# Two cross-attention layers and two feed-forwards on one core: the attentions' first weights are looked at, scaled and split inside the normalization

## The chip, the cores and the metric

The kernel runs on one core of a Trainium2 chip as one program. The metric is the time of one execution in microseconds on the device; the median of three runs is 2303.86 (2298.23 to 2304.62).

## The reference, cut to what matters

The input x is 2048 rows of 512 (8 batches of 256 tokens), the context 2048 rows of 256. Each of the two layers is an attention and a feed-forward, each added to x after a normalization of x without gain (mean and variance over 512). Layer 0's attention:

```python
q = (hidden_states @ Wq).reshape(B, Sq, H, D)            # 16 heads of 128
k = (encoder_hidden_states @ Wk).reshape(B, Skv, H, D)
v = (encoder_hidden_states @ Wv).reshape(B, Skv, H, D)
q = rmsnorm(q, gq)
k = rmsnorm(k, gk)
scores = jnp.einsum('bqhd,bkhd->bhqk', q, k) * scale
attn = jax.nn.softmax(scores, axis=-1)
out = jnp.einsum('bhqk,bkhd->bqhd', attn, v)
return out.reshape(B, Sq, H * D) @ Wo
```

Its feed-forward quantizes weights to three values and activations to 8 bits: silu(gate) * val, then out. Layer 1's attention has 16 heads of queries and 8 of keys and values, no rmsnorm, and a mask over the context; its feed-forward takes its weights from a table of 16 values by index.

## The kernel before, in words

The program is a row of stages, and each is a block in which the five engines run their own lists of instructions, ordered by semaphores; a barrier of all engines lies between two blocks. The stages: `load_inputs` (L108: context and x come in, the context is scaled and split into two float16 halves), then for layer 0 `normalize_all` (L182), the attention block (L413) and `ffn0` (L1399, in two blocks: weights, then tokens), for layer 1 `normalize_all`, the attention block, and `ffn1` (L1905).

Every exact product is three float16 matmuls of upper and lower halves (`exact_product`, L70). So float32 weights must be split: `look` (L341) takes the largest magnitude of a piece of 512 columns on VectorE; `dve_mat_tops` (L845) reduces these to one value for each of the four matrices; SP writes them to HBM (`sp_row`, L852) and reads them back broadcast over the partitions (`sp_tops`, L857); `prepare_step` (L864) turns them into powers of two; `split_hi` (L685) writes the upper half on ScalarE, `split_lo` (L919) the rest on VectorE. A group is four heads: 12 pieces in layer 0 (4 query, 2 key, 2 value, 4 output), 10 in layer 1 (4, 1, 1, 4). The first projections wait for the query and key pieces, the value projection for the value's.

`normalize_all` works in four groups of four tiles of 128 tokens. VectorE takes the statistics of a group, two groups ahead; GpSimd makes root and shift from them; ScalarE centers a tile into `xn`; TensorE transposes it into one of four PSUM banks; ScalarE writes the upper half of the bank to `xT`, VectorE the lower half (`low`, L240), which frees the bank. From the second group on ScalarE centers tile t and writes the upper half of tile t-4 in turn (L284). SP loads the first group's weights at its start (`prefetch`, L347), and VectorE looks at them ahead of the lower halves of the last group (L252); in layer 0 the statistics wait for x (L228).

The attention block then runs 32 steps (4 groups of 8 batches). Ahead of its loops stands the first step's work: on VectorE `dve_mat_tops`, in layer 1 the mask (`dve_mask`, L834), nine `prepare_step`s and the `split_lo`s (L1311), on ScalarE the `split_hi`s (L1280), on SP `sp_row` and `sp_tops` (L1173), on TensorE the first projections behind a wait for the split weights (L1264). Later groups' weights are loaded, looked at and split inside the loops.

The buffer `stage` holds a group's float32 weights. In layer 0 it also takes the first three pieces of the feed-forward's weights at the end of the attention. `Scope` gives out memory and semaphores; where `zero_semaphores` (L64) is called, SP clears the scope's semaphores at its end.

## Time and profile before

| | |
|---|---|
| median of 3 runs | 2303.86 us |
| profiled execution, own time | 2299.98 us |
| its span | 2298.2 us |
| mean granted TensorE clock | 0.954 |
| TensorE busy | 2019.1 us (88%) |
| VectorE busy | 1551.0 us (67%) |
| ScalarE busy | 1135.5 us (49%) |
| GpSimd busy | 766.3 us (33%) |

The span is from the first to the last instruction; the own time of the execution has some 2 us around it. A timeline row gives the start and duration of a run of like instructions (x12 are twelve), and in brackets how long the engine had been idle and what released it. A line such as L75 is that of a helper, so the tile's name says what is computed. An engine's share of busy time is a mean over stages; the wait in front of the first work of a stage is read from the timeline.

### The profile page before, as it was taken

The numbers are of one execution on the slowest core, as the hardware profiler recorded it, in microseconds if no ns is written. First come the engines' busy times: TensorE is split into PE (matmuls) and PEld (weight loads), VectorE is DVE, ScalarE is ACT, GpSimd is POOL, SyncE is SP. The second block draws the span as 40 slices with busy tenths as digits, with TensorE's granted clock in tenths as the row PEclk, the third lists the DMA queues.
The fourth block names the chain that finished last, engine by engine and source line by source line (L and its number), as shares of the span: only waits on it lengthen the run. The fifth ranks groups of instructions, "written<-read, shape, count | busy, mean of one in ns | idle before, by whom it ended". The sixth has DMA issues, their size and how long they took to land. (4 is left out here: it accounts for less than half of the span.)

```text
span 2298.2 us, 46725 instructions
## 1 busy us (share of the span) xinstructions
PE 2019.1 (88%) x11878; PEld 1164.2 (51%) x11878; DVE 1551.0 (67%) x3602; ACT 1135.5 (49%) x2356; POOL 766.3 (33%) x1398
## 2 busy tenths in 40 slices
PE   2599999999999943999479999999997887999999
PEld 2355555555555521444256666666674543444444
DVE  6587778778777767999668778687665887212211
ACT  4456556655655546777444435344442677211211
POOL 1346555555645533565123333333332001000000
PEclk9799999999999976999689999999999997999999
DMA  4334533443334361000132333322222541000000
GB/s 164 92 64 75 119 69 73 101 92 69 72 82 112 68 197 41 0 0 0 55 83 61 102 61 88 70 61 55 60 59 52 141 109 39 1 19 16 3 18 18
DMA packets 367975, 152.94 MB, mean 67 GB/s; under 512 B 341824, under 2 KB 343872, under 8 KB 366336
## 3 DMA queue, kind: packets, MB, share of 16 engines
q1 hardware_dynamic: 367728, 151.73, 27.8%
q8 instruction: 45, 0.74, 0.1%
q14 instruction: 58, 0.48, 0.1%
q10 hardware_dynamic: 144, 0.00, 0.0%
HBM read 63.58 MB, written 4.21 MB: 29 GB/s over the span
## 5 line engine op out<-in xcount | busy, mean ns | idle before, releaser
L616 ACT ACTIVATE l0x_probs<-l0x_score,l0x_bias,l0x_gain_q 128x256 f32<-128x256 f32 x256 | 142.2, 565 | 212.8 <-DVE l0x_bias L763 212.2
L616 ACT ACTIVATE l1x_probs<-l1x_masked,l1x_bias 128x256 f32<-128x256 f32 x256 | 127.7, 499 | 153.2 <-DVE l1x_halves L798 87.9
L75 PE MATMUL l1x_proj<-l_xT,l1x_W 128*128 (+1 forms) x1536 | 180.9, 274 | 22.5 <-DVE l1x_W L921 21.7
L75 PE MATMUL l0x_proj<-l0x_W,all_cT 128*128 (+1 forms) x768 | 178.1, 382 | 24.6 <-DVE l0x_W L921 24.6
L75 PEld LDWEIGHTS l1x_proj<-l_xT,l1x_W 128*128 (+1 forms) x1536 | 150.6, 98 | 56.2 <-DVE l1x_W L921 22.0
L75 PE MATMUL l0x_out<-l0x_W,l0x_oT 128*128 (+1 forms) x768 | 177.7, 382 | 0.0
L1054 POOL TENSOR_SCALAR l1x_recip_up<-l1x_recip,l1x_mask_now 128x2 f32<-128x2 f32 x128 | 47.0, 367 | 377.3 <-DVE l1x_recip L779 281.3
L75 PE MATMUL l1x_out<-l1x_W,l1x_oT 128*128 (+1 forms) x768 | 171.0, 379 | 0.0
L75 PE MATMUL l0x_proj<-l0x_W,l_xT 128*128 (+1 forms) x768 | 171.0, 379 | 0.0
L798 DVE SCALAR_TENSOR_TENSOR l0x_halves<-l0x_probs,l0x_recip_up,l0x_halves 128x256 f16<-128x256 f32 x256 | 112.9, 482 | 51.8 <-POOL l0x_halves L1059 49.4
L2072 PE MATMUL f1w_sums<-f1w_hot,f1w_spread 128*128 128x344 f16 (+1 forms) x688 | 124.8, 333 | 23.6 <-DVE f1w_hot L2055 23.4
L1081 POOL TENSOR_TENSOR l0x_root<-l0x_variance,all_minus_half 128x4 f32<-128x4 f32 x128 | 135.6, 1060 | 10.7
L798 DVE SCALAR_TENSOR_TENSOR l1x_halves<-l1x_probs,l1x_recip_up,l1x_halves 128x256 f16<-128x256 f32 x256 | 115.9, 494 | 30.8 <-POOL l1x_halves L1059 30.1
L1059 POOL TENSOR_SCALAR l1x_halves<-l1x_probs,l1x_recip_up 128x256 f16<-128x256 f32 x256 | 125.9, 505 | 25.8 <-POOL l1x_recip_up L1054 25.8
L771 DVE CUSTOM_DVE_ANT_0 l1x_masked<-l1x_score,l1x_mask_now,l1x_coef_now 128x256 f32<-128x256 f32 x256 | 111.0, 479 | 28.5 <-PE l1x_score L75 26.8
L2148 DVE SCALAR_TENSOR_TENSOR f_hid<-f_up,f_fac,f_silu 128x512 f32<-128x512 f32 x44 | 33.0, 751 | 143.3 <-PE f_up L75 143.3
L1059 POOL TENSOR_SCALAR l0x_halves<-l0x_probs,l0x_recip_up 128x256 f16<-128x256 f32 x256 | 120.1, 483 | 25.7 <-POOL l0x_recip_up L1054 25.7
L75 PEld LDWEIGHTS l0x_proj<-l0x_W,all_cT 128*128 (+1 forms) x768 | 75.5, 98 | 103.9 <-DVE l0x_W L921 24.9
L2055 DVE TENSOR_SCALAR f1w_hot<-f1w_idx,f1w_entry 128x512 f16<-128x512 f16 (+1 forms) x304 | 111.3, 441 | 23.4 <-ACT f1w_idx L1992 21.2
L75 PE MATMUL l0x_score<-l0x_kT,l0x_qT 128*128 128x256 f16 x768 | 96.0, 275 | 34.2 <-DMA l0x_kT<-l0x_k_halves 32.8
L75 PE MATMUL f_gate<-f_xT,f_gu 128*128 (+1 forms) x528 | 123.7, 385 | 2.2 <-PEq L187 2.2
L1054 POOL TENSOR_SCALAR l0x_recip_up<-l0x_recip 128x2 f32<-128x2 f32 x128 | 26.6, 208 | 288.1 <-DVE l0x_recip L779 228.4
(248 smaller groups left out, 4401.4 us busy)
## 6 DMA issues: line engine op xcount, KB each, us to landing
f1w_idx<-in_gu_idxT SPq DMA_DIRECT2D x32, 344.0 KB, 4.5
l_stage<-in_wq SPq DMA_DIRECT2D x8, 1024.0 KB, 5.2
l_stage<-in_wo SPq DMA_DIRECT2D x8, 1024.0 KB, 8.2
f1w_idx<-in_down_idxT SPq DMA_DIRECT2D x42, 128.0 KB, 2.6
all_x<-in_x SPq DMA_DIRECT2D x4, 1024.0 KB, 13.5
f0w_late<-in_out_wT SPq DMA_DIRECT2D x4, 1024.0 KB, 11.1
out_x<-all_x SPq DMA_DIRECT2D x16, 256.0 KB, 2.0
l_stage<-in_gate_wT SPq DMA_DIRECT2D x3, 1024.0 KB, 5.2
```

The source lines that it names most:

```text
L75: mm = pe.matmul(out, lhs(a, k), rhs(b, k), start=first and n == 0, stop=last and n == len(passes) - 1)
L616: ins = nc.scalar.activation(probs[:, h % 2, qt, :], src, ACT.Exp, bias=bias[:, h, qt:qt + 1], scale=gain_q[:, qt, h:h + 1] if rms else -1 ...
L771: ins = nc.vector.tensor_tensor_reduce(masked[:, h % 2, qt, :], score_ps[h % 2][:, qt, :], mask_now[:, 0:S], coef_now[:, 0:1], 3.0e38, ALU ...
L798: ins = nc.vector.scalar_tensor_tensor(out=halves[:, h % 2, LO, qt, :], in0=probs[:, h % 2, qt, :], scalar=recip_up[:, h, qt:qt + 1], in1= ...
L1054: nc.gpsimd.tensor_scalar(recip_up[:, h, :], recip[:, h, :], PROB_UP if rms else mask_now[:, S:S + 1], 1.0, ALU.mult, ALU.mult).then_inc(s ...
L1059: ins = nc.gpsimd.tensor_scalar(halves[:, h % 2, HI, qt, :], probs[:, h % 2, qt, :], recip_up[:, h, qt:qt + 1], 1.0, ALU.mult, ALU.mult)
L1081: nc.gpsimd.tensor_tensor(root[:, n, :], variance[:, n, :], g.minus_half[:, 0:HG], ALU.pow).then_inc(s_root, 1)
L2055: nc.vector.tensor_scalar(hot[:, j, 0:cols], idx16[:, half, 0:cols], entry[:, j:j + 1], None, ALU.is_equal).then_inc(s_hot, 1)
L2072: mm = nc.tensor.matmul(sums[half][:, n, 0:width], spread[:, j, :, :].rearrange("p a c -> p (a c)"), hot[:, j, n * width:(n + 1) * width], ...
L2148: nc.vector.scalar_tensor_tensor(out=hid[:, f % 2, :], in0=up_ps[f % 2][:, :], scalar=fac[:, 3:4], in1=silu[:, f % 2, :], op0=ALU.mult, op ...
```

## The change

The weights' loading becomes a function (`load_weights`) outside the attention, and `stage` with its semaphores lives in a scope around both layers. Layer 0's first weights are issued in `load_inputs`, between the context and x. Layer 1's are issued by SP in the feed-forward of layer 0, behind its bias loads. `normalize_all` takes more hooks: the looks, the small maxima and in layer 1 the mask come first in layer 0 (ahead of all statistics) and behind the first two groups' statistics in layer 1; SP writes and reads back the maxima within that block; the nine preparing steps stand ahead of VectorE's lower halves of the first group; ScalarE splits the query and key pieces (6 in layer 0, 5 in layer 1) between the third and the fourth group, VectorE takes their remainders behind its lower halves of the second group. In the attention block only the other pieces are left: in layer 0 behind the first two squares on ScalarE, in layer 1 ahead of the first query halves. The first block of the feed-forward now clears its semaphores at its end. The memory and functions of the attention that move behind the normalization in the text are otherwise the same and left out here; the moved functions `look`, `dve_mat_tops`, `sp_row`, `sp_tops`, `prepare_step`, `dve_mask`, `split_hi` and `split_lo` are unchanged.

```diff
@@ -105,7 +105,7 @@
 
 
 
-def load_inputs(nc, io, g, x_arrived):
+def load_inputs(nc, io, g, x_arrived, stage, s_stage):
 
 
     with Scope(nc, "load") as s:
@@ -124,6 +124,7 @@
         def _(sp):
             for k in range(KC):
                 sp.dma_start(ctx32[:, k, :], io["ctxT"][k * P:(k + 1) * P, :]).then_inc(s_ctx[k], 16)
+            load_weights(sp, io, 0, stage, s_stage, 0)
             for n in range(4):
                 sp.dma_start(g.x[:, 4 * n:4 * n + 4, :],
                              io["x"].rearrange("(t p) d -> p t d", p=P)[:, 4 * n:4 * n + 4, :]).then_inc(x_arrived[n], 16)
@@ -179,7 +180,8 @@
 
 
 
-def normalize_all(nc, g, xT, stage, prefetch=None, measure=None, arrived=None):
+def normalize_all(nc, g, xT, stage, prefetch=None, measure=None, arrived=None, prepare=None, weights_high=None,
+                  weights_low=None):
 
 
 
@@ -244,14 +246,20 @@
                                                    in1=columns(HI, t), op0=ALU.mult, op1=ALU.subtract).then_inc(s_lo, 1)
 
             last = NT // G - 1
+            if measure and arrived:
+                measure(dve)
             statistics(0)
             statistics(1)
+            if measure and not arrived:
+                measure(dve)
             for i in range(last + 1):
                 if i + 2 <= last:
                     statistics(i + 2)
-                if i == last and measure:
-                    measure(dve)
+                if i == 0 and prepare:
+                    prepare(dve)
                 low(i)
+                if i == 1 and weights_low:
+                    weights_low(dve)
             dve.wait_ge(s_lo, G + NT)
 
         @block.tensor
@@ -289,11 +297,36 @@
                     nc.scalar.activation(xn[:, t % G, :], g.x[:, t, :], ACT.Identity, bias=shift[:, t:t + 1],
                                          scale=rstd[:, t:t + 1]).then_inc(s_xn, 1)
                     nc.scalar.activation(columns(HI, t - G), bank[t % G][:, :, :], ACT.Copy, scale=X_UP).then_inc(s_hi, 1)
+                if i == 2 and weights_high:
+                    weights_high(act)
             high(NT // G - 1)
 
 
 
-def attention(nc, io, g, layer, xT, stage, x_arrived=None, last_load=None):
+def layout(layer):
+
+    KV = HG if layer == 0 else HG // 2
+    WK = KV * P
+    pieces = [KD, KC * WK // 512, KC * WK // 512, HG]
+    return KV, WK, pieces, [sum(pieces[:n]) for n in range(5)]
+
+
+def load_weights(sp, io, layer, stage, s_stage, group, which=(0, 1, 2, 3)):
+
+    KV, WK, pieces, starts = layout(layer)
+    wq, wk, wv, wo = io["wq"][layer], io["wk"][layer], io["wv"][layer], io["wo"][layer]
+    for m, (w, width) in enumerate(((wq, HG * P), (wk, WK), (wv, WK))):
+        if m in which:
+            rows = KD if m == 0 else KC
+            sp.dma_start(stage[:, starts[m] * 512:starts[m + 1] * 512].rearrange("p (k c) -> p k c", k=rows),
+                         w.rearrange("(k p) n -> p k n", p=P)[:, :, ds(group * width, width)]).then_inc(s_stage, 16)
+    if 3 in which:
+        sp.dma_start(stage[:, starts[3] * 512:starts[4] * 512].rearrange("p (k c) -> p k c", k=HG),
+                     wo.rearrange("(h p) n -> p h n", p=P)[:, ds(group * HG, HG), :]).then_inc(s_stage, 16)
+
+
+
+def attention(nc, io, g, layer, xT, stage, s_stage, x_arrived=None, last_load=None):
 
 
 
...
+        def prefetch(sp):
+            if not rms:
+                load_mask(sp)
+            sp_row(sp, 0)
+            sp_tops(sp, 0)
+
+        def measure(dve):
+            for n in range(NP):
+                look(dve, 0, n)
+            dve_mat_tops(dve, 0)
+            if not rms:
+                dve_mask(dve)
+
+        def prepare(dve):
+            for step in range(PREP_STEPS):
+                prepare_step(dve, 0, 0, step)
+
+        def high(act):
+            for n in range(starts[2]):
+                split_hi(act, 0, 0, n)
+
+        def low(dve):
+            for n in range(starts[2]):
+                split_lo(dve, 0, 0, n, n + 1)
+
+        normalize_all(nc, g, xT, f"l{layer}n", prefetch, measure, x_arrived, prepare, high, low)
...
@@ -1170,8 +1214,6 @@
 
         @block.sync
         def _(sp):
-            sp_row(sp, 0)
-            sp_tops(sp, 0)
             if rms:
                 def keys(a):
                     for tt in range(ST):
@@ -1280,14 +1322,13 @@
         @block.scalar
         def _(act):
             prime(act, "act")
-            for n in range(starts[3]):
+            if rms:
+                act_square(act, 1, 0)
+                act_square(act, 1, 1)
+            for n in range(starts[2], NP):
                 split_hi(act, 0, 0, n)
             if rms:
-                act_square(act, 1, 0)
-            for n in range(starts[3], NP):
-                split_hi(act, 0, 0, n)
-            if rms:
-                for n in range(1, 4):
+                for n in range(2, 4):
                     act_square(act, 1, n)
                 act_k(act, 1, 0)
                 act_v(act, 1, 0)
@@ -1311,28 +1352,26 @@
         @block.vector
         def _(dve):
             prime(dve, "dve")
-            dve_mat_tops(dve, 0)
-            if not rms:
-                dve_mask(dve)
-            for step in range(PREP_STEPS):
-                prepare_step(dve, 0, 0, step)
-            for n in range(starts[3]):
-                split_lo(dve, 0, 0, n, n + 1)
-
             if rms:
-                for n in range(4):
-                    dve_sum(dve, 1, n)
-                    split_lo(dve, 0, 0, starts[3] + n, starts[3] + n + 1)
+                dve_sum(dve, 1, 0)
+                dve_sum(dve, 1, 1)
+                for n in range(starts[2], starts[3]):
+                    split_lo(dve, 0, 0, n, n + 1)
+                for n in range(2):
+                    split_lo(dve, 0, 0, starts[3] + 2 * n, starts[3] + 2 * n + 1)
+                    split_lo(dve, 0, 0, starts[3] + 2 * n + 1, starts[3] + 2 * n + 2)
+                    dve_sum(dve, 1, 2 + n)
                 dve_k(dve, 1, 0)
                 dve_v(dve, 1, 0)
                 dve_k(dve, 1, 1)
                 dve_v(dve, 1, 1)
             for n in range(QKL):
                 if not rms:
-                    split_lo(dve, 0, 0, starts[3] + n, starts[3] + n + 1)
+                    split_lo(dve, 0, 0, starts[2] + n, starts[2] + n + 1)
                 dve_qk(dve, 1, n)
             if not rms:
-                split_lo(dve, 0, 0, starts[3] + QKL, NP)
+                for n in range(starts[2] + QKL, NP):
+                    split_lo(dve, 0, 0, n, n + 1)
                 dve_v(dve, 1, 0)
             for h in range(2):
                 dve_bias(dve, 1, h)
@@ -1396,7 +1435,7 @@
                  src[:, (n % 4) * rows:(n % 4 + 1) * rows, :]).then_inc(loaded, 16)
 
 
-def ffn0(nc, io, g, early, s_load):
+def ffn0(nc, io, g, early, s_load, stage, s_stage):
 
 
 
@@ -1414,6 +1453,7 @@
             total = q.ps("total", [P, 4])
             s_ones, s_part_act, s_part_dve, s_part1, s_sum, s_dve, s_bound, s_inside, s_rounded, s_w = (
                 q.sem(n) for n in ("ones", "part_act", "part_dve", "part1", "sum", "dve", "bound", "inside", "rounded", "w"))
+            q.zero_semaphores()
             block = q.enter_context(nc.Block())
 
             BY_DVE = (4, 5, 7, 10)
@@ -1558,6 +1598,7 @@
             for n, name in enumerate(("gate_b", "val_b")):
                 sp.dma_start(bias[n], io[name].rearrange("(a n) -> a n", a=1).broadcast_to([P, F0])).then_inc(s_bias, 16)
             sp.dma_start(obias[:, :], io["out_b"].rearrange("(a n) -> a n", a=1).broadcast_to([P, D])).then_inc(s_bias, 16)
+            load_weights(sp, io, 1, stage, s_stage, 0)
             sp.wait_ge(s_bias, 48)
 
         def counts(t, c):
@@ -2186,21 +2227,25 @@
     with Scope(nc, "all") as s:
         g = Shared(s)
         x_arrived = [s.sem(f"x{n}") for n in range(4)]
-        load_inputs(nc, io, g, x_arrived)
-        with Scope(nc, "l0") as q:
-
-            memory = [q.sb("stage", [P, EARLY[0] * F0]), q.sb("xT", [P, EARLY[1] * F0])]
-            early = [m[:, n * F0:(n + 1) * F0] for m, count in zip(memory, EARLY) for n in range(count)]
-            s_load = [q.sem(f"load{n}") for n in range(12)]
-
-            def last_load(sp, n):
-                load_piece(sp, io, n, early[n], s_load[n])
-
-            xT = memory[1][:, :].bitcast(F16).rearrange("p (a k t) -> p a k t", a=2, k=KD)
-            attention(nc, io, g, 0, xT, memory[0], x_arrived, last_load)
-            ffn0(nc, io, g, early, s_load)
-        with Scope(nc, "l1") as q:
-            attention(nc, io, g, 1, q.sb("xT", [P, 2, KD, T], F16), q.sb("stage", [P, 10 * 512]))
+        with Scope(nc, "mid") as mid:
+            s_stage = [mid.sem(f"stage{layer}") for layer in range(2)]
+            stage = mid.sb("stage", [P, EARLY[0] * F0])
+            mid.zero_semaphores()
+            load_inputs(nc, io, g, x_arrived, stage, s_stage[0])
+            with Scope(nc, "l0") as q:
+
+                memory = [stage, q.sb("xT", [P, EARLY[1] * F0])]
+                early = [m[:, n * F0:(n + 1) * F0] for m, count in zip(memory, EARLY) for n in range(count)]
+                s_load = [q.sem(f"load{n}") for n in range(12)]
+
+                def last_load(sp, n):
+                    load_piece(sp, io, n, early[n], s_load[n])
+
+                xT = memory[1][:, :].bitcast(F16).rearrange("p (a k t) -> p a k t", a=2, k=KD)
+                attention(nc, io, g, 0, xT, stage, s_stage[0], x_arrived, last_load)
+                ffn0(nc, io, g, early, s_load, stage, s_stage[1])
+            with Scope(nc, "l1") as q:
+                attention(nc, io, g, 1, q.sb("xT", [P, 2, KD, T], F16), stage, s_stage[1])
         ffn1(nc, io, g)
 
 
```

## Rows read from the trace of the kernel before

**Rows 1.** Page, 40 slices of the span: TensorE's granted clock in tenths.
```profile
PEclk9799999999999976999689999999999997999999
```

**Rows 2.** Timeline, layer 0's start: start us, duration us, engine, line, operation, count, [idle before].
```profile
1.66 6.73 SPq L128 DMA_DIRECT2D all_x<-in_x  x4
...
20.69 1.29 DVE L233 BATCH_NORM_STATS2 l0n_stats<-all_x 128x6 f32<-128x512 f32 x2 [0.62 <-PEq L111]
...
23.43 1.27 DVE L233 BATCH_NORM_STATS2 l0n_stats<-all_x 128x6 f32<-128x512 f32 x2
...
28.20 0.25 POOL L214 TENSOR_SCALAR l0n_rstd<-l0n_mean_var 128x4 f32<-128x4 f32 x1 [16.10 <-DVE l0n_mean_var L236]
...
30.27 2.93 ACT L275 ACTIVATE l0n_xn<-all_x,l0n_shift,l0n_rstd 128x512 f32<-128x512 f32 x4 [13.17 <-POOL l0n_shift L221]
...
33.11 0.80 ACT L289 ACTIVATE l0n_xn<-all_x,l0n_shift,l0n_rstd 128x512 f32<-128x512 f32 x1
...
34.29 0.80 ACT L289 ACTIVATE l0n_xn<-all_x,l0n_shift,l0n_rstd 128x512 f32<-128x512 f32 x1
...
48.97 7.20 DVE L344 TENSOR_REDUCE l0x_tops<-l_stage 128x1 f32<-128x512 f32 x12
...
56.08 2.47 DVE L243 SCALAR_TENSOR_TENSOR l_xT<-l0n_bank,l_xT 128x512 f16<-128x512 f32 x4
...
60.02 0.34 DVE L849 TENSOR_REDUCE l0x_mat_tops<-l0x_tops 128x1 f32<-128x4 f32 x4 [1.46 <-DVE l_xT L243]
...
66.21 1.05 DVE L876 TENSOR_REDUCE l0x_top<-l0x_all_tops 128x4 f32<-128x512 f32 x1 [5.85 <-DMA l0x_all_tops<-tops]
...
69.27 0.20 DVE L911 TENSOR_SCALAR l0x_factor<-l0x_factor 128x1 f32<-128x1 f32 x1
...
69.59 5.01 ACT L691 ACTIVATE l0x_W<-l_stage,l0x_piece_scale 128x512 f16<-128x512 f32 x8 [19.14 <-DVE l0x_factor L911]
...
70.35 5.39 DVE L921 SCALAR_TENSOR_TENSOR l0x_W<-l_stage,l0x_piece_scale,l0x_W 128x512 f16<-128x512 f32 x8 [0.88 <-ACT l0x_W L691]
...
74.47 4.52 PE L75 MATMUL l0x_proj<-l0x_W,all_cT 128*128 128x512 f16 x12 [24.64 <-DVE l0x_W L921]
...
84.69 0.59 ACT L630 ACTIVATE l0x_natural<-l0x_proj 128x512 f32<-128x512 f32 x1
```

**Rows 3.** Timeline, layer 1's start, same columns.
```profile
1107.64 1.29 DVE L233 BATCH_NORM_STATS2 l1n_stats<-all_x 128x6 f32<-128x512 f32 x2 [0.62 <-PEq L1403]
...
1131.26 6.01 DVE L344 TENSOR_REDUCE l1x_tops<-l_stage 128x1 f32<-128x512 f32 x10
...
1137.19 2.47 DVE L243 SCALAR_TENSOR_TENSOR l_xT<-l1n_bank,l_xT 128x512 f16<-128x512 f32 x4
...
1141.39 1.22 DVE L838 TENSOR_SCALAR l1x_mask_add<-l1x_mask 128x2048 f32<-128x2048 uint8 x1
...
1144.83 0.17 DVE L841 TENSOR_SCALAR l1x_mask_add<-l1x_any_valid 128x8 f32<-128x8 f32 x1
...
1146.98 1.05 DVE L876 TENSOR_REDUCE l1x_top<-l1x_all_tops 128x4 f32<-128x512 f32 x1 [1.98 <-DMA l1x_all_tops<-tops]
...
1150.01 0.15 DVE L916 TENSOR_SCALAR l1x_factor<-l1x_factor 128x1 f32<-128x1 f32 x1
...
1153.84 4.16 PE L75 MATMUL l1x_proj<-l_xT,l1x_W 128*128 128x256 f16 x24 [21.72 <-DVE l1x_W L921]
```

**Rows 4.** Stretches: length, busy per engine (instructions), clock, DMA share, GB/s.
```profile
6.00:9.00 3.00, 0.00 (x0) 0.00 (x0) 2.41 (x3) 0.00 (x0) 0.00 (x0) 1.00 0.95 365
...
897.00:900.00 3.00, 1.42 (x6) 0.63 (x7) 0.72 (x2) 1.77 (x3) 1.62 (x4) 0.50 0.18 68
...
920.00:1085.00 165.00, 160.39 (x910) 75.61 (x908) 153.03 (x336) 126.62 (x174) 97.77 (x106) 1.00 0.00 0
```

**Rows 5.** DMA queues, 1155 to 1750 us: packets, MB, share of 16 engines.
```profile
q8 instruction: 27, 0.44, 0.3%
q14 instruction: 20, 0.16, 0.1%
```

228 lines of the change are left out of this document (106 added, 122 removed).

## The prediction

> **What bounds the kernel now.** I read the page first: TensorE's granted clock is near full in all but a few of the 40 slices [rows 1], so it seldom stands. The dips are where one stage hands over to the next, so I read the timeline there. In layer 0 TensorE waits 24.64 us for the first two-part weights before its first projection at 74.47 [rows 2]; in layer 1 it waits 21.72 us, until 1153.84 [rows 3]. Nothing else fills these two gaps. Inside them stands a serial chain: the looks at the weights on VectorE (7.20 us in layer 0, 6.01 in layer 1), the last group of the normalization, the maxima written out and read back by two DMAs, the scale computation, and the first splits on ScalarE and VectorE. Everything behind is a chain of stages with barriers between them, so a stage that begins earlier moves the end by as much, unless its own beginning gets longer.
>
> **Prices.** From [rows 2]: a look is 7.20/12 = 0.60; statistics of four tiles 23.43 - 20.69 = 2.74; root and shift on GpSimd 30.27 - 28.20 = 2.07; ScalarE's pair (center one tile, write the upper half of another) 34.29 - 33.11 = 1.18, so 4.7 for a group; a lower half 2.47/4 = 0.62; tops written and read back 66.21 - 60.36 = 5.85; scales 66.21 to 69.47 = 3.3; a split on ScalarE 5.01/8 = 0.63, on VectorE 5.39/8 = 0.67.
>
> **Layer 0, replayed in the new order.** The weights' four DMAs (3.1 MB) now go between the context (2.1 MB) and x (4.2 MB). At the 365 GB/s of the early flood [rows 4] the weights are in about 14 us after the start of the flow, near 17, and x near 28; now, by the same rate, x is in near 19. SP must issue 8 large transfers; the four of x took 6.73 us, to 8.39, because the queue was full [rows 2]. Holding the same backlog, the last issue ends 3.1 MB / 0.37 = 8.4 us later, at 16.8, before VectorE ends the load stage (it starts the next at 20.69). So:
> - VectorE: 12 looks and four small maxima 20.7 to 28.3; statistics of groups 0, 1 and 2 to 31.0, 33.8, 36.5; the tops are back at 28.3 + 5.85 = 34.2, so the scales follow at once, to 39.8; lower halves of group 0 to 42.3; statistics of group 3 to 45.0.
> - ScalarE: group 0 can be centered when its shift is there, at 31.0 + 2.1 = 33.1. Now that is 30.27, though the statistics end at 23.5: GpSimd begins only at 28.20, whatever holds it. Taking that as a fixed moment, the 7.6 us put in front delay this step by 2.8 only. Center group 0 to 36.0, group 1 to 40.7. Group 2 needs a bank of group 0 read and refilled: 39.8 + 0.7 + 0.8 = 41.3, to 46.0. Then 6 splits (3.8) to 49.8, group 3 to 54.6, last upper halves behind the transposes to about 56.8.
> - VectorE: lower halves of group 1 to 47.5, 6 split remainders to 51.5, groups 2 and 3 behind ScalarE, end 57.5. Now this point is 56.08 + 2.47 = 58.55.
> - Barrier and priming: VectorE needs 1.47 now (58.55 to 60.02), of which 10 semaphore additions; TensorE has 5. I take 1.0: first projection at 58.5 instead of 74.47, **16.0 us earlier**.
>
> Behind that point six splits are left. They stand between the second and third squares on ScalarE. Projections 0 and 1 end 4.5 us after the start (now 4.52 for their 12 matmuls), the second square and copy at 5.6, six splits at 9.4, the last two squares and copies at 11.7. Now the last copy ends at 85.28, which is 10.8 after the start [rows 2]. The keys' split waits in ScalarE's order behind it, so the first scores come **0.9 later**. Projection 4 waits for two more split remainders, ready by 8, and TensorE reaches it at 9.5: hidden. Bounds of this give-back: 0, if the keys were late anyway, and 3.8 (all six splits bare). Layer 0: -15.1.
>
> **Layer 1.** Its weights are issued by SP behind the three bias loads in the feed-forward. Between 920 and 1085 the DMA share there is 0.00, and the biases take until about 898 [rows 4], so 2.6 MB (7 us) lie beside compute. Four issues on a queue with nothing behind them: 0. The ten semaphores cleared between the two blocks of the feed-forward are at most 0.7 us of SP in front of the bias loads; these need to be there only by the first use of a projection, 10 us later: 0, at worst 0.7.
> - VectorE from 1107.64: statistics 0 and 1 to 1113.2, ten looks to 1119.2, maxima to 1119.5, the mask (1141.39 to 1145.00 now, 3.6) to 1123.1, statistics 2 to 1125.9, scales (1146.98 to 1150.16 now, 3.2; tops back at 1125.3) to 1129.1, lower halves 0 to 1131.6, statistics 3 to 1134.3 [rows 3].
> - ScalarE: groups 0 and 1 to about 1120 as now; group 2 waits for the first lower half and the transposes behind it, 1130.6: this is the price, ten microseconds. To 1135.3; 5 splits to 1138.5; group 3 to 1143.2; last halves 1145.7. VectorE ends 1146.4 (now 1139.66). First projection at 1147.4 instead of 1153.84: **-6.4**.
> - After it, five splits lie beside the first projection (4.16 us on TensorE [rows 3]): hidden. Two remainders instead of one stand before the value's remainder and the first bias on VectorE: **+0.7**. Worst, all five bare: +3.1. Layer 1: -5.7.
>
> The reason that layer 1 gains so much less: there the looks, the mask and the scales all stand in front of VectorE's first lower half, and in the present order that half comes at 9 us after the stage's start. What is removed is only the wait for the tops, the splits and the barrier's place in front of them.
>
> **Sum.** -15.1 - 5.7 = -20.8. The profiled execution took 2299.98 (span 2298.2), which gives 2279.2. The median of the runs, 2303.86, is 3.9 above it, and I state the forecast against that: 2283.
>
> **TensorE's clock.** The feed-forward's first projections show what a stand costs: granted clock 0.50 in 897 to 900 [rows 4], the lower of its two levels, 1.2 GHz, after TensorE had stood. Layer 0's first 12 matmuls (4.52 us) come after such a stand too. With the transposes ending 2 us before the first projection TensorE may keep its clock: at most half of the 4.52, so 2.3 us gained in layer 0. The other way, layer 0's transposes have longer pauses and may run slower, by the same order. I take 0.
>
> **Rivals.**
> 1. Give-back: the remaining splits lie bare in both layers. The sum loses 3.8 - 0.9 and 3.1 - 0.7, so -15.5: 2288. For it: ScalarE is in order, and squares and query halves stand behind the splits. Against: TensorE has 11 us of projections in layer 0 to cover. Chance 0.14.
> 2. The load stage's end: if SP's backlog is smaller in transfers than in bytes, SP holds the barrier until the last x transfer can be queued, about 2.8 us before x is all in (28 - 2.8 = 25), 4.5 us late: -16.3, 2288. For it: an issue of 6.73 us for four. Against: the same backlog argument leaves 3.3 us of slack. Chance 0.1.
> 3. More gain, 2277: the clock stays up and GpSimd's late start at 28.20 was caused by the weights' flood behind it, so nothing else moves. Chance 0.08.
> 4. Nothing measurable: normalization in both layers stretches by the whole of what is moved (ScalarE's 11 splits 6.9, looks 13.2), as if no cover existed. The replay finds free time on both engines, so 0.03; 2301.
> 5. Slower: code. The loops of both attentions (32 steps each) are the same code at other addresses. Instruction transfers in layer 1's attention are only 27 and 20 packets on their two queues, of all engines together [rows 5], less than two for each step, so the loops mostly stay resident. If a loop straddled differently and an engine on the path fetched in every step, each at the 2 us or so that a small transfer takes to land (tops 5.85 for two), 64 steps cost 128 us, and 2410 would result; at only a third of a microsecond a step (20.8/64) the gain is gone, and at 0.6 it is 2300 + 21 = 2321. Chance 0.04.
> The Trainium skill bears on this rival ("Runtime: NRT & Kernel Launch", Instruction fetch mechanics): a taken branch whose target lies outside the two pages held forces a fetch before going on. By that rule a changed layout could cost in each step; the packets counted above speak for loops that fit, and no row shows a stall of that kind.
>
> **Chances and range.** The forecast itself holds 0.61, with 2278 to 2288 around it for the unknown barrier and clock terms and for the spread of the runs. About 0.3% (6.9 us) is what a measurement of this kernel can tell from no change. Faster by more: forecast, rivals 1, 2, 3, together about 0.92, taken 0.91; within: 0.05; slower: 0.04. The range 2274 to 2293 leaves out rivals 4 and 5 and the tails.
>
> **What would show it.** Right: the first layer-0 projection at 57 to 61 and layer 1's about 38 to 41 us after that stage's first statistics (46.2 now); no wait of TensorE for the first weights' remainder; the looks at 20.7 in layer 0; the four loads of layer 1 between 877 and 890; the steps of the loops as long as now. Wrong: looks in layer 0 that start at 23 or later (rival 2), the last copy of the first squares ending more than 13 us behind the first projection (rival 1), more instruction packets in the attentions (rival 5), or ScalarE's group 2 in layer 0 starting well after 42.

## Result: 21 us less, and the profile after

The changed kernel takes 2281.88 us (median of 6 runs, 2277.80 to 2291.04), the kernel before 2302.66 (6 runs, 2298.23 to 2304.62): 0.9916 of it, interval 0.9904 to 0.9928, and the medians differ by 20.8 us. The ratio, which the intervals belong to, makes it 19.3 us (16.6 to 22.1). A second series of six gave 2283.10 and 0.9908 (0.9892 to 0.9924), 20.1 us by the medians. The forecast was 2283, within 2274 to 2293.

The profiled execution of the changed kernel is its longest, 2291.04 us (span 2289.2). So its stages are read below beside a second profile of the same kernel (after_again, 2284.29), and no single difference of 1 to 3 us in it is taken for an effect of the change before that one shows it too.

The timeline of layer 0's start, changed kernel (start us, duration us, engine, line, operation, tiles, count, [idle before <- what ended it]); it answers to [rows 2]:

```profile
3.65 0.96 SPq L324 DMA_DIRECT2D mid_stage<-in_wo  x1
4.65 11.68 SPq L129 DMA_DIRECT2D all_x<-in_x  x4
...
12.30 0.38 POOL L151 PARTITION_ALL_REDUCE load_gall<-load_top  x1 [10.16 <-issue]
...
21.26 7.21 DVE L366 TENSOR_REDUCE l0x_tops<-mid_stage 128x1 f32<-128x512 f32 x12 [0.62 <-PEq L111]
...
31.68 0.26 POOL L216 TENSOR_SCALAR l0n_rstd<-l0n_mean_var 128x4 f32<-128x4 f32 x1 [19.00 <-DVE l0n_mean_var L240]
...
33.76 0.81 ACT L283 ACTIVATE l0n_xn<-all_x,l0n_shift,l0n_rstd 128x512 f32<-128x512 f32 x1 [16.08 <-POOL l0n_shift L223]
...
36.95 1.05 DVE L439 TENSOR_REDUCE l0x_top<-l0x_all_tops 128x4 f32<-128x512 f32 x1
...
42.16 0.81 ACT L297 ACTIVATE l0n_xn<-all_x,l0n_shift,l0n_rstd 128x512 f32<-128x512 f32 x1 [0.72 <-PE l0n_bank L274]
...
46.90 3.79 ACT L404 ACTIVATE l0x_W<-mid_stage,l0x_piece_scale 128x512 f16<-128x512 f32 x6
47.66 4.06 DVE L493 SCALAR_TENSOR_TENSOR l0x_W<-mid_stage,l0x_piece_scale,l0x_W 128x512 f16<-128x512 f32 x6
...
55.47 3.28 DVE L245 SCALAR_TENSOR_TENSOR l_xT<-l0n_bank,l_xT 128x512 f16<-128x512 f32 x5 [0.50 <-ACT l_xT L299]
...
60.18 4.98 PE L75 MATMUL l0x_proj<-l0x_W,all_cT 128*128 128x512 f16 x12 [2.79 <-DVEq L1196]
...
70.18 2.75 PE L75 MATMUL l0x_proj<-l0x_W,all_cT 128*128 128x512 f16 x12
...
78.86 2.72 PE L75 MATMUL l0x_score<-l0x_kT,l0x_qT 128*128 128x256 f16 x12 [5.05 <-DMA l0x_kT<-l0x_k_halves]
```

Read it from the bottom: TensorE's stand in front of the first projection is 2.79 us where it was 24.64, and that projection starts at 60.18 instead of 74.47. The maxima's read (the row at 36.95) has no idle time in front of it, where it had 5.85: the trip through memory now lies beside the statistics. The first six splits stand between 46.90 and 51.7, inside the normalization. (The row at 55.47 ends at 58.75: VectorE's last lower half.)

Layer 1's start, same view; it answers to [rows 3]:

```profile
883.98 0.51 SPq L321 DMA_DIRECT2D mid_stage<-in_wv  x1
...
1097.92 1.29 DVE L235 BATCH_NORM_STATS2 l1n_stats<-all_x 128x6 f32<-128x512 f32 x2 [0.62 <-PEq L1442]
...
1103.37 5.99 DVE L366 TENSOR_REDUCE l1x_tops<-mid_stage 128x1 f32<-128x512 f32 x10
...
1109.65 1.22 DVE L486 TENSOR_SCALAR l1x_mask_add<-l1x_mask 128x2048 f32<-128x2048 uint8 x1
...
1115.90 1.01 DVE L439 TENSOR_REDUCE l1x_top<-l1x_all_tops 128x4 f32<-128x512 f32 x1
1118.98 2.47 DVE L245 SCALAR_TENSOR_TENSOR l_xT<-l1n_bank,l_xT 128x512 f16<-128x512 f32 x4
...
1120.99 0.81 ACT L297 ACTIVATE l1n_xn<-all_x,l1n_shift,l1n_rstd 128x512 f32<-128x512 f32 x1 [10.47 <-PE l1n_bank L274]
...
1133.68 3.28 DVE L245 SCALAR_TENSOR_TENSOR l_xT<-l1n_bank,l_xT 128x512 f16<-128x512 f32 x5 [0.49 <-ACT l_xT L299]
...
1138.39 5.18 PE L75 MATMUL l1x_proj<-l_xT,l1x_W 128*128 128x256 f16 x24 [2.78 <-DVEq L1196]
```

From the first statistics to the first projection it is 40.5 us, where it was 46.2. VectorE is busy for 36.9 of the 39.0 us from the first statistics to its last lower half; ScalarE stands for 10.47 us in front of its group 2.

Where the time of the whole execution went, from the first and last starts of marker instructions (us; worked out from the traces, one profiled execution each; "step" is from the mark above to this one, and "last output" is VectorE's last update of x in the attention):

```
                            before   after  after_again  l0_only  l1_only
first projection, layer 0     74.5    60.2     59.5       59.4     74.4
first score, layer 0          92.0    78.9     77.4       78.0     92.2
step to last output, layer 0 747.5   751.1    748.0      748.9    749.0
step to layer 1's statistics 268.1   267.9    267.4      267.4    267.6
step to its first score       55.4    50.7     50.5       56.6     50.6
step to its last output      609.9   616.4    613.5      610.9    609.8
step to the end              525.2   524.2    525.7      523.2    523.5
span                        2298.2  2289.2   2282.5     2285.0   2292.6
```

Both gains are in their own stages in every profile that has them: 13.1 to 14.6 us in front of layer 0's first score, 5.7 at layer 1's first projection and 4.7 to 5.0 at its first score. Most of the rest of the spread is in the two rows of the attentions' loops. That is what the experiments had to explain: "after" gave back 3.6 and 6.5 us there.

### The profile page after: what moved, and what is told of

Same layout as the page of the kernel before. It is cut to its first block and busy times, and to the rows that moved or that the text cites. A ratio compares the mean times of both kernels' runs of the same rounds, so it can differ in the third digit from the quotient of the medians.

```text
span 2289.2 us, 46705 instructions
## 1 busy us (share of the span) xinstructions
PE 2019.0 (88%) x11848; PEld 1164.0 (51%) x11878; DVE 1550.4 (68%) x3602; ACT 1135.6 (50%) x2356; POOL 768.0 (34%) x1398
## 3 DMA queue, kind: packets, MB, share of 16 engines
HBM read 63.58 MB, written 4.21 MB: 30 GB/s over the span
## 5 line engine op out<-in xcount | busy, mean ns | idle before, releaser
L933 DVE SCALAR_TENSOR_TENSOR l0x_halves<-l0x_probs,l0x_recip_up,l0x_halves 128x256 f16<-128x256 f32 x256 | 112.9, 482 | 51.7 <-POOL l0x_halves L1103 49.2
L75 PE MATMUL l0x_score<-l0x_kT,l0x_qT 128*128 128x256 f16 x768 | 97.2, 277 | 38.9 <-DMA l0x_kT<-l0x_k_halves 37.5
L1103 POOL TENSOR_SCALAR l0x_halves<-l0x_probs,l0x_recip_up 128x256 f16<-128x256 f32 x256 | 120.1, 482 | 25.7 <-POOL l0x_recip_up L1098 25.7
L75 PEld LDWEIGHTS l0x_proj<-l0x_W,l_xT 128*128 (+1 forms) x768 | 75.1, 98 | 90.7 <-issue 0.2
```

Of the source, the lines that this page charges most:

```text
L75: mm = pe.matmul(out, lhs(a, k), rhs(b, k), start=first and n == 0, stop=last and n == len(passes) - 1)
L933: ins = nc.vector.scalar_tensor_tensor(out=halves[:, h % 2, LO, qt, :], in0=probs[:, h % 2, qt, :], scalar=recip_up[:, h, qt:qt + 1], in1= ...
L1103: ins = nc.gpsimd.tensor_scalar(halves[:, h % 2, HI, qt, :], probs[:, h % 2, qt, :], recip_up[:, h, qt:qt + 1], 1.0, ALU.mult, ALU.mult)
```

## Experiments

All ratios are to the kernel before, timed in the same series on the same chip; each of the four series ran on another chip. Its own medians in them were 2303.16, 2308.90, 2305.32 and 2307.57 us; the intervals hold the spread within a series, not this one between them. Code below is cut to the lines that matter.

### One layer at a time, and the changed kernel again

after_again has no edit.

> The changed kernel once more, for a profile of a typical execution. Theory: its time is again 0.9916 of the kernel before (20 to 21 us less), the first projection of layer 0 again at about 60.2 and that of layer 1 about 40.5 us after that stage's first statistics; and the 3.6 us (layer 0) and 5.7 us (layer 1) that the two attentions' loops lost in the profile of after against the profile of before are the spread of executions and will not be there in the same places. Rival: the loops lose these microseconds in each execution, through the new addresses of the code or of the buffers, and the time is still 0.9916 only because stages elsewhere gained what was not seen.

Measured: 0.9908 (0.9892 to 0.9924). First projections at 59.51 and 40.5 us behind layer 1's first statistics. The loops again: 748.0 and 613.5. So layer 0's excess is mostly gone and half of layer 1's stays. Most of layer 0's 3.6 us stood in the first step of its loop (from one batch's update of x to the next), 26.58 us long in "after" for 23.64 in the kernel before, with the granted clock at 0.94 in it. That isn't the change's: the step is 26.25 us in l1_only, which has the old layer 0, and 24.76 here. What stays of layer 1's excess is in one step, the 8th, which is read further down.

l0_only: only layer 0 takes the new order; layer 1's loads, looks, scales and splits are as before, while the moved memory and the cleared semaphores stay.

> Layer 0 as in the changed kernel (weights loaded in front of x, looks, scales and six splits inside the normalization), layer 1 as in the kernel before. Theory: the two gains are independent and add up, and layer 0 holds about 14 us of them (the first scores came 13.1 us earlier in the profile): 0.9940 of the kernel before, 2288 to 2290. Rival: layer 1 brings nothing in the end, since its attention gave 5.7 us back in the profile: then layer 0 holds it all, 0.9916, 2282.

Measured: 2289.24, 0.9938 (0.9924 to 0.9952), 14 us less: the theory's figure.

l1_only: the same the other way round.

> Layer 0 as in the kernel before, layer 1 as in the changed kernel (weights loaded in the feed-forward, looks, scales and five splits inside the normalization). Theory: stage start to first projection 40.5 us instead of 46.2, and 5 to 6 us less in all: 0.9977 of the kernel before. Rival: the gain is given back behind the first projection (five splits beside it, and the first bias on VectorE 12.4 instead of 10.75 us behind it): 0 to 4 us less, 0.9985 to 1.0000.

Measured: 2301.10 (12 runs), 0.9993 (0.9981 to 1.0005), only 1.6 us less, although its trace has the whole 4.9 us in front of the first score and no loss in layer 1's loop (609.8). By its time the rival, by its trace the theory. But the profiled execution is the fastest of the twelve, 2294.43, 6.7 us under their median; what the others lost is in no trace. The last run below takes it up and doesn't settle it.

l1_weights_late:

```
-            load_weights(sp, io, 1, stage, s_stage, 0)      # in the feed-forward
...
+                load(sp, 0)                                 # in layer 1's normalization, ahead of the mask's load
```

> The changed kernel with the loads of layer 1's first weights put back from the feed-forward to the start of layer 1's normalization, ahead of the mask's load; the looks stay where the change put them. Theory: 2.6 MB need 7 us at the 365 GB/s of the early flood and about 2 us more to the first byte, so the looks start near 10 us after the stage's start instead of 5.6, VectorE stands for four of them, and since VectorE is busy for nearly all of this stage, all of it is lost: about +4 us, 0.9934 of the kernel before. Rival: the wait is filled, as ScalarE has 10 us of idle time in this stage: 0.9916, no difference from the changed kernel.

Measured: 0.9929 (0.9912 to 0.9946), 4.3 us above after_again in the same series; the intervals of the two overlap, so the trace decides. Layer 1's looks in its timeline:

```profile
1103.38 6.03 DVE L366 TENSOR_REDUCE l1x_tops<-mid_stage 128x1 f32<-128x512 f32 x10 [3.84 <-DMA mid_stage<-in_wo]
...
1138.44 4.96 PE L75 MATMUL l1x_proj<-l_xT,l1x_W 128*128 128x256 f16 x24 [2.78 <-DVEq L1197]
```

The looks wait 3.84 us for the last weights, and the first projection comes 44.4 us behind the first statistics instead of 40.5: all 4 us arrive there, none of it is absorbed. The load in the feed-forward is worth 4 of layer 1's 5.7 us at the first projection; without it the new order gains 1.8. (The two profiled spans are alike all the same, 2282.3 and 2282.5, since the loop of layer 1 takes 610.4 us here and 613.5 in after_again.)

### What bounds the normalization now

low_first (the effect of the edit; in the run it stands behind a flag):

```
                 if i + 2 <= last:
                     statistics(i + 2)
-                if i == 0 and prepare:
-                    prepare(dve)
                 low(i)
+                if i == 0 and prepare:
+                    prepare(dve)
```

> The changed kernel, but in both layers VectorE writes the lower halves of group 0 ahead of the scale computation instead of behind it. It tells which engine bounds the normalization now. Theory: VectorE does (looks, statistics, lower halves, mask, scales and split remainders add up to 35.5 of its 37.5 us in layer 0 and 37 of 39 in layer 1), so ScalarE's 10.5 us of idle time in front of its group 2 in layer 1 costs little: ScalarE's group 2 starts about 4 us sooner in layer 1, and the first projection only 1 to 2 us sooner (38.5 to 39.5 us behind the first statistics, now 40.5); in layer 0, where the upper halves of group 0 are not ready in time, 0 to +1 us. In all 0.990 to 0.992 of the kernel before. Rival: the ten microseconds of ScalarE were the price of the change in layer 1, as the prediction had it, and all of the 4 us come off the first projection of layer 1.

Measured: 0.9907 (0.9888 to 0.9926). In layer 1 ScalarE's group 2 starts 20.2 us behind the first statistics instead of 23.1, 2.9 us sooner (the theory had 4), and the first projection 39.2 instead of 40.5: 1.3 us. The theory, and against the prediction's sentence that ScalarE's ten idle microseconds are "the price".

l1_mask_low: the same edit in layer 1 only, and

```
             dve_mat_tops(dve, 0)
-            if not rms:
-                dve_mask(dve)
...
             prime(dve, "dve")
+            if not rms:
+                dve_mask(dve)
```

> The changed kernel, layer 0 untouched; in layer 1 the mask's three operations (3.6 us of VectorE) go out of the normalization to the start of the attention's block, beside the first projection, and group 0's lower halves stand ahead of the scales. Theory: VectorE bounds this normalization, so the first projection comes by the mask's 3.6 us and 1 to 2 us of the order earlier: 35.5 to 36.5 us behind the first statistics (now 40.5), and VectorE is free enough behind it that the first scores' bias keeps its 10.8 to 12.4 us: 0.989 of the kernel before. Rival: the mask pushes the query's and key's remainders and the first bias back by its own 3.6 us, and only the 1 to 2 us of the order are left: 0.991.

Measured: 2279.57, 0.9884 (0.9862 to 0.9906), the lowest time and ratio of this study. Layer 1's start in its timeline:

```profile
1115.14 0.81 ACT L299 ACTIVATE l1n_xn<-all_x,l1n_shift,l1n_rstd 128x512 f32<-128x512 f32 x1 [4.01 <-POOL l1n_shift L223]
...
1133.79 4.27 PE L75 MATMUL l1x_proj<-l_xT,l1x_W 128*128 128x256 f16 x24 [3.05 <-DVEq L1197]
1134.19 1.23 DVE L488 TENSOR_SCALAR l1x_mask_add<-l1x_mask 128x2048 f32<-128x2048 uint8 x1 [1.83 <-DVE l_xT L245]
...
1137.89 1.47 PE L75 MATMUL l1x_proj<-all_cT,l1x_W 128*128 128x256 f16 x12
```

The first statistics are at 1098.54 here, so the first projection comes 35.3 us behind them. The mask's work now starts beside that projection, and the second one follows it without a gap: the first score is 44.6 us behind the first statistics, where it was 50.7 in "after" (of these 6.1 us 0.9 are the first projection's own length, 4.27 for 5.18, on which more below). The mask is hidden entirely there.

VectorE's busy time shows why. From the first statistics to its last lower half, in "after", low_first and l1_mask_low (columns: length, then busy time of TensorE, its weight loads, VectorE, ScalarE, GpSimd with their instructions, granted clock, DMA share, GB/s):

```profile
1097.92:1136.96 39.04, 14.43 (x64) 11.55 (x64) 36.87 (x84) 22.39 (x37) 6.88 (x16) 0.56 0.05 14
1096.11:1133.83 37.72, 14.28 (x64) 12.93 (x64) 36.78 (x84) 22.84 (x37) 6.87 (x16) 0.56 0.05 14
1098.54:1132.36 33.82, 13.38 (x64) 11.50 (x64) 33.00 (x81) 22.83 (x37) 6.87 (x16) 0.60 0.05 16
```

VectorE was the bound. The order took 1.2 us out of its idle time (2.2 to 0.9) and the stage 1.3; the mask's three operations took 3.8 us out of its busy time and the stage 3.9.

### The give-back in layer 0, and the barrier

wo_later: ScalarE and VectorE split the output weights (4 of the 6 pieces left) behind the query's halves, and VectorE's list of semaphores to raise begins with `(s_v_lo, NV)`.

> The changed kernel with two edits that the trace keeps apart. In layer 0 four of the six splits left behind the first projection (the output weights') go behind the query's halves, so that two of 0.63 us stand between the second and the third square. In both layers VectorE raises the semaphore that TensorE's first projection waits for first among its ten. Theory of the splits: the third and fourth squares wait for TensorE's own 36 matmuls and not for the splits, so nothing is given back by them, and first projection to first score stays at 17.9 to 18.7 us. Rival: the six splits push the copies back, as the prediction's 0.9 us had it, and the stretch falls to about 17.5 or below. Theory of the semaphore: the step from VectorE's last lower half to the first projection, 1.4 us, shortens by the two or three additions ahead of it now, 0.1 to 0.2 us in each layer; rival: not at all, since the barrier sets it. Together 0.990 to 0.992 of the kernel before.

Measured: 0.9915 (0.9896 to 0.9933). TensorE in its timeline:

```profile
59.97 4.82 PE L75 MATMUL l0x_proj<-l0x_W,all_cT 128*128 128x512 f16 x12 [2.79 <-DVEq L1196]
...
69.81 2.75 PE L75 MATMUL l0x_proj<-l0x_W,all_cT 128*128 128x512 f16 x12
...
77.53 2.44 PE L75 MATMUL l0x_score<-l0x_kT,l0x_qT 128*128 128x256 f16 x12 [4.09 <-DMA l0x_kT<-l0x_k_halves]
```

From the last group of projections to the first score it is 7.72 us, 8.68 in "after" (70.18 to 78.86) and 8.66 in after_again: the rival holds, the splits do push the keys back, by 0.95. In the three profiles with the old layer 0 this stretch is 7.92 to 8.04, and 8.31 to 8.80 in those with the new one and the splits in their place, so the change itself gives back some 0.6 there. The semaphore's place does nothing: from the end of the last lower half (58.53) to the projection is 1.44 us, 1.43 in "after".

But wo_later loses more behind the first score than it gains in front of it. The next group's weights can be loaded only when these four pieces have been split, so SP issues them 2.9 us later than in after_again (75.27 there), and their transfers push back those of the probabilities (issued from 83.96 on):

```profile
78.13 0.40 SPq L321 DMA_DIRECT2D mid_stage<-in_wq  x1
...
100.00 1.48 PE L75 MATMUL l0x_out<-l0x_probsT,l0x_v 128*128 128x256 f16 x12 [2.49 <-DMA l0x_probsT<-l0x_halves]
```

The transposing transfers of the probabilities take 5.8 us (median of three in this stretch) from issue to landing, 3.1 in after_again, and from the first score to the first update of x it is 27.1 us, 24.4 to 24.9 in the twelve profiles without this edit. So 0.95 us are won and 2.3 to 2.7 lost.

### GpSimd's fixed moment

l0_stats_first: in layer 0 too `statistics(0)`, `statistics(1)` ahead of `measure(dve)`, and the lower halves ahead of the scales.

> The changed kernel with layer 0's normalization in layer 1's order: statistics of groups 0 and 1, then the looks, and the lower halves of group 0 ahead of the scales. The weights are still loaded in front of x. It shows whether GpSimd's first operation of this stage, at 28.20 in the kernel before though the statistics had ended at 23.5, is held by a fixed moment. Theory: it is not bound to the order of VectorE's work and comes at 27 to 29 again, although the first statistics end near 24, and the first projection comes 0 to 2 us earlier than in the changed kernel (58 to 60). Rival: the late start belonged to the kernel before (its weights' loads were being issued and moved just then), and GpSimd starts near 24.5.

Measured: 0.9909 (0.9892 to 0.9926); first projection at 59.11. GpSimd's timeline:

```profile
11.85 0.38 POOL L151 PARTITION_ALL_REDUCE load_gall<-load_top  x1 [9.72 <-DVE load_top L163]
28.65 0.25 POOL L216 TENSOR_SCALAR l0n_rstd<-l0n_mean_var 128x4 f32<-128x4 f32 x1 [16.42 <-issue]
```

The statistics start at 20.8 (20.7 in the kernel before), their first group ends near 24, and GpSimd still starts at 28.65 with "issue" as the end of its idle time, that is, waiting for nothing that the profile shows. It was 28.20 in the kernel before. The rival (the loads issued just then) is out, since here they were issued 20 us earlier. It comes 16.4 us behind the end of the partition maximum's row here and 16.1 in the kernel before [rows 2], where the maximum's row is

```profile
11.72 0.38 POOL L150 PARTITION_ALL_REDUCE load_gall<-load_top  x1 [9.59 <-DVE load_top L162]
```

Whether that operation holds GpSimd for so long, or something else does until this moment, isn't told apart, since the maximum stands at nearly the same time in both.

### The loops: stands of VectorE at the borders of groups

Of the steps from one batch's residual update to the next, 31 in each loop, most agree within 0.6 us in all profiles. Those that don't are, in layer 0, the 1st, 4th, 8th, 16th and last, and in layer 1 the 2nd, 8th, 10th, 16th, 18th and last; the 8th and 16th are those at the border between two groups of heads (so is the 24th, which agrees within 0.3 us). Layer 1's 8th is 23.94 us in "after" and 23.91 in after_again, 20.84 in the kernel before, 21.34 in l0_only, 20.90 in l1_only. VectorE in this step, "after":

```profile
1317.35 1.02 DVE L933 SCALAR_TENSOR_TENSOR l1x_halves<-l1x_probs,l1x_recip_up,l1x_halves 128x256 f16<-128x256 f32 x2 [1.85 <-POOL l1x_halves L1103]
1322.13 0.69 DVE L952 SCALAR_TENSOR_TENSOR l1x_qT<-l1x_proj,l1x_qT 128x512 f32 x1 [3.76 <-ACT l1x_qT L812]
```

The same in l1_only:

```profile
1327.34 1.02 DVE L950 SCALAR_TENSOR_TENSOR l1x_halves<-l1x_probs,l1x_recip_up,l1x_halves 128x256 f16<-128x256 f32 x2 [1.58 <-POOL l1x_halves L1120]
1330.98 0.69 DVE L969 SCALAR_TENSOR_TENSOR l1x_qT<-l1x_proj,l1x_qT 128x512 f32 x1 [2.62 <-issue]
```

VectorE stands for 2.62 or 3.76 us between two instructions in the border's body. The releaser that the row of "after" names is a chance neighbour: ScalarE had finished the upper half that this instruction reads 5.4 us earlier. TensorE waits for the key's lower half behind it, 1.17 us in l1_only and 2.57 in "after", and in "after" its clock falls. The middle two quarters of this step in "after" (columns as above):

```profile
1318.90:1324.89 5.99, 3.42 (x29) 2.59 (x27) 2.48 (x4) 0.96 (x2) 0.00 (x0) 0.95 0.36 48
1324.89:1330.88 5.99, 5.99 (x38) 3.95 (x37) 2.79 (x11) 3.05 (x10) 0.82 (x3) 0.77 0.00 0
```

In l1_only all four quarters are at 1.00. So the step is 3 us longer with 1.1 us more of VectorE's stand. The clock's part of it can be read in two kernels with the same stand of TensorE: 2.46 us in after_again and 2.48 in pad128 (below). In the 6 us behind it, after_again first:

```profile
1317.82:1323.82 6.00, 6.00 (x33) 3.59 (x34) 2.89 (x12) 1.96 (x6) 0.00 (x0) 0.72 0.00 0
1320.36:1326.36 6.00, 6.00 (x45) 4.30 (x46) 4.15 (x17) 3.15 (x10) 1.20 (x3) 1.00 0.00 0
```

TensorE runs 33 matmuls in the one and 45 in the other, and the step is 23.91 and 22.64: the lower clock costs some 1.3 us (one profile each). The length of the stand alone doesn't say whether the clock falls. At these borders it stayed at 1.00 behind stands of 2.29 us (low_first), 2.40 (l1_mask_low) and 2.48 (pad128), and fell behind 1.92 (pad64), 2.01 (l0_stats_first) and 2.46. The number of instruction loads is the same in "after" and l1_only, 45 and 58 packets on their two queues.

pad64 and pad128 move VectorE's code:

```
             link = Chain(dve, s_dve)
+            for _ in range(64):          # 128
+                nc.vector.engine_nop()
             dve.wait_ge(s_gains, 16)
```

> The changed kernel with 64 empty instructions on VectorE at the very start, where it waits for the first loads anyway; nothing else differs, but all later code of VectorE stands 64 instructions further on. It asks why the 8th step of layer 1's attention (the border between the first two groups of heads) takes 23.9 us in both profiles of the changed kernel and 20.8 to 21.4 in those of the kernel before and of each layer's change alone. In that step VectorE stands 3.3 to 3.8 us ahead of the query's remainder instead of 2.6, TensorE then stands over 2 us for it and its granted clock falls for some microseconds. Theory: the place of VectorE's code relative to its instruction loads sets the length of this stand, so that the padding changes it, and the step takes under 22.5 or over 25 us, with the other steps of this layer as before. Rival: it comes from the data or the queues and not from the place of the code: 23.9 again. The whole time moves by no more than 3 us, 0.990 to 0.992 of the kernel before, in either case.

> The same with 128 empty instructions. Theory of the place: the 8th step of layer 1's attention differs again, from the changed kernel's 23.9 or from the step with 64, by more than 1 us. Rival: 23.9 again, as with 64.

Measured: with 64, 0.9904 (0.9876 to 0.9932), with 128, 0.9902 (0.9878 to 0.9926). Layer 1's 8th step is 21.55 and 22.64 instead of 23.9, figures of the theory, and with 64 the 16th step is 23.47, where it is 20.96 to 22.23 in all other kernels. But the other runs take the proof away: l1_weights_late, whose edit touches only SP's list and leaves VectorE's as it is in "after", has 21.37, and the further kernels without padding have 21.37 (combined), 22.06 (low_first), 22.35 (l1_mask_low), 23.31 (l0_stats_first) and 24.26 (wo_later). So this step varies by 3 us without any padding, and what sets it stays open. What the padding does show is in layer 0: its 8th and 16th steps are 23.16 and 23.11 with 64, and 25.1 to 25.7 in "after", in all kernels without padding and with 128. The four runs of pad64 are too few to see these 4.5 us in its time; its interval is 6 us wide on either side.

Last, l1_only_pad, the same 64 in l1_only:

> Layer 1's change alone, as in l1_only, with 64 empty instructions on VectorE at the very start. l1_only took only 1.6 us less than the kernel before by its runs (interval -4.4 to +1.2), although its trace shows 5.0 us less in layer 1's normalization. Theory: the 5.0 us are gained and some executions lose a part of them in stands at borders of the loops behind which TensorE's clock falls, which differ with the place of the code: with the padding the time is nearer to 5 us less, 0.9975 to 0.9985 of the kernel before. Rival: the gain of layer 1 alone is really below 3 us whatever the place: 0.999 to 1.000.

Measured: 2297.11, 0.9958 (0.9945 to 0.9972), more than the theory asked, and outside its figures as well as the rival's. Only part of the distance to l1_only is the kernel's: the medians of the two kernels differ by 4.0 us, those of the kernel before in the two series by 4.4 the other way. The two profiled executions hardly differ (spans 2293.7 here, 2292.6 in l1_only, whose profile is of its fastest run). Two steps of layer 0 differ cleanly, the 8th and the 16th: 25.44 and 25.14 us in l1_only, 23.22 and 23.12 here, as in pad64. VectorE in the 8th in l1_only:

```profile
289.66 0.16 DVE L931 RECIPROCAL l0x_recip<-l0x_rowsum 128x2 f32<-128x2 f32 x1
292.44 0.69 DVE L909 TENSOR_REDUCE l0x_negmax<-l0x_score 128x2 f32<-128x512 f32 x1 [2.62 <-issue]
```

and with the padding:

```profile
292.74 0.16 DVE L933 RECIPROCAL l0x_recip<-l0x_rowsum 128x2 f32<-128x2 f32 x1
292.83 0.69 DVE L911 TENSOR_REDUCE l0x_negmax<-l0x_score 128x2 f32<-128x512 f32 x1
```

The stand of 2.62 us between the same two instructions is gone. One of the two instruction queues of the whole execution (the other has 45 packets in both), l1_only first:

```profile
q14 instruction: 58, 0.48, 0.1%
q14 instruction: 50, 0.41, 0.1%
```

Eight instruction loads fewer; pad64 has 50 too, all other kernels 58 or 59. So by both measures, the steps' length and the loads, and in both padded kernels, the place of VectorE's code decides on these two stands of layer 0, worth 2.0 to 2.4 us a step. The Trainium skill ("Runtime: NRT & Kernel Launch", Instruction fetch mechanics) says that a taken branch whose target lies outside the two pages held makes the engine wait for the fetch; these two stands lie at borders between groups and go with the place of the code, as that rule would have it. No run here shows the pages themselves.

### Everything together

combined: statistics first in layer 0, lower halves first in both layers, the mask behind the normalization, the output weights' splits behind the query's halves.

> A version meant to beat both kernels: the changed kernel with statistics ahead of the looks in layer 0 (first projection at 59.1 instead of 59.5 to 60.2), group 0's lower halves ahead of the scales in both layers, the mask's operations behind layer 1's normalization (first projection 35.4 us behind the first statistics instead of 40.5), and layer 0's output-weight splits behind the query's halves (the first score about 1.0 us sooner behind the projections). Theory: they add up, -5.2 -0.5 to -1 -1.0, some 7 us less than the changed kernel: 0.9880 to 0.9890 of the kernel before. Rival: what is gained in layer 1's normalization is given back in its attention's loop, whose 8th step is 1 to 3 us longer wherever both layers are changed: 0.990.

Measured: 2280.97, 0.9893 (0.9875 to 0.9912). Layer 0's first score is at 75.9 (77.4 to 78.9), layer 1's 46.3 us behind its first statistics (50.5 and 50.7): 2 and 4 us, as the theory had it, except that TensorE's first projection in layer 1 took 5.28 us instead of the 4.27 of l1_mask_low. But its profile has 753.7 us in layer 0's loop, where the changed kernel has 748.0 and 751.1. Some 2 us of it are wo_later's loss (26.8 us from the first score to the first update of x, TensorE standing 2.49 us for the probabilities again); the rest are the 1st and 4th steps, 25.99 and 25.92 us at a granted clock of 0.93, which are long in l1_mask_low too (26.35 and 25.33). The rival was right about a give-back and wrong about its layer. It beats the kernel before by 24 us, and the changed kernel by 1 to 2 that its intervals don't separate; l1_mask_low, with fewer edits, has the same.

## Why the prediction came out

**Layer 0's normalization, -16.0 forecast, -14.3 to -15.1 measured** at the first projection. The order of the replay was right at each row (maxima back without a wait, center at 33.76 for 33.1, ScalarE's group 2 at 42.16 for 41.3, splits to 50.7 for 49.8). Three terms were small by a little: the load stage ends 0.57 late (looks at 21.26 for 20.7, the partition maximum at 12.30 for 11.72 before), the stage itself took 37.5 for 36.8, and the barrier 1.43 where 1.0 was taken. That sums to the 1.7 us of "after". The first is mostly the execution's: the looks start at 20.81 in after_again. The barrier's 1.47 stood in the rows; it was argued down by counting TensorE's fewer semaphores, but TensorE waits for VectorE there ([2.79 <-DVEq L1196]), and wo_later showed that the order of VectorE's list doesn't matter either; from VectorE's last lower half to the first projection it is 1.42 to 1.44 us wherever a layer has the new order.

**GpSimd at a fixed moment**: right; the 7.6 us of looks and maxima in front cost the first center 3.5 (33.76 for 30.27), 2.8 in the replay.

**SP's backlog**: the last issue of x ends at 16.33, forecast 16.8, and the looks start at 21.26, not at 23 or later. Rival 2 is out.

**The give-back of layer 0, +0.9**: 0.6 against the kernel before, 0.95 for the four splits that wo_later moves. Right in mechanism and size; rival 1 (3.8) is out. The first 12 matmuls took 4.98 and 4.21 us (4.52 before), 4.08 to 5.30 in all profiles and 4.52 to 5.30 in the three with the old layer 0, so the clock term of 0 is right as a mean and unknown by 1 us in any one execution. Rival 3's clock is out: TensorE's granted clock is 0.50, its lower level of 1.2 GHz, at the start of the first projection of both layers, though its last transposes ended only 2.8 us before. In "after" it had been 0.50 during those transposes already (52 to 58 us); in after_again it was 1.00 from 56 to 59 and then 0.50 in the projection. The rows of "after":

```profile
60.20:62.20 2.00, 2.00 (x5) 0.70 (x6) 0.00 (x0) 0.00 (x0) 0.00 (x0) 0.50 0.01 4
...
1138.40:1140.40 2.00, 2.00 (x10) 1.40 (x11) 0.94 (x1) 2.00 (x4) 0.99 (x2) 0.50 0.02 4
```

**Layer 1's normalization, -6.4 forecast, -5.7 measured** (40.5 for 39.8 from the first statistics; the end of VectorE's work 39.04 for 38.8, and the barrier's 0.4 again). The step that failed in it is a reading, not a number: "this is the price, ten microseconds" blamed ScalarE's idle time. low_first took 2.9 us of it away and won 1.3; moving 3.8 us of busy time off VectorE won 3.9. A replay that adds up one engine's busy time would have said so: 37 of 39 us.

**Behind layer 1's first projection, +0.7 forecast**: +0.6, and where it was forecast, at the first bias on VectorE. TensorE's second batch of scores waits for that bias, before and "after":

```profile
1165.62 1.55 PE L75 MATMUL l1x_score<-l1x_kT,l1x_qT 128*128 128x256 f16 x12 [1.08 <-DVE l1x_bias L771]
...
1151.82 1.55 PE L75 MATMUL l1x_score<-l1x_kT,l1x_qT 128*128 128x256 f16 x12 [1.70 <-DVE l1x_bias L906]
```

It starts 2.55 us behind the first score before (1163.07) and 3.17 in "after" (1148.65), 3.17 in low_first too, and 2.56 in l0_only, which has the old layer 1. The first score itself comes 10.3 and 10.0 us behind the first projection, 9.2 before, because TensorE's first 24 matmuls took 5.18 and 4.94 us instead of 4.16 at the lower clock. That isn't the change's either. l0_only, with the old order and a stand of 21.5 us in front, has the longest of all profiles:

```profile
1140.17 5.30 PE L75 MATMUL l1x_proj<-l_xT,l1x_W 128*128 128x256 f16 x24 [21.53 <-DVE l1x_W L499]
```

and low_first and l1_mask_low, with the new one, have 4.20 and 4.27. How long the clock stays at its lower level there, 1.1 us up or down, is the single execution's; the clock's term of 0 stands, with that spread.

**Rival 5, code**: the prediction let it hold only if the loops fetched in each step (2321 and more), and so gave it 0.04. That form is false; most steps agree within 0.6 us in all kernels. But the mechanism exists on a smaller scale: two stands of 2.4 to 2.8 us at borders of layer 0 which 64 instructions of padding removed. They are alike in the kernel before and the changed one, so they cost the change nothing. Layer 1's 8th step, 3 us longer in both profiles of the changed kernel, was not traced to a cause. Single steps of that size should have stood in the range as plus or minus 3 us, beside the rival.

**The sum** of -20.8 met 20.8, in part by luck: the stages show -14.6 and -5.0 us in after_again, 1 us less than forecast, the ratio of the runs makes it 19.3 instead of 20.8, and the runs of the kernel before differ by more than that between series. What isn't settled is l1_only's 1.6 us where its trace has 5: the spread of executions and of series is of that size, but no pair of runs isolates it, and its slower executions have no trace.

## What to carry to other kernels

When work is moved into another stage, add up each engine's busy time in that stage first: the engine that fills it is the bound, and only what leaves that engine (here the mask) comes off one for one; idle time of the others is no price. Put what needs a trip through memory (maxima out and back, weights in) early enough that other work of the same engine covers it. Before work is put off, ask which buffer it frees and what is loaded into it then: in wo_later these loads met the next transfers and cost more than the move had won. And expect single steps of a loop to differ by 2 to 3 us between executions and with the place of the code, so judge a gain of that size by the stage marks of several traces, with the unchanged stage of another kernel beside them, not by one ratio or one profile.
